# An adapter projection with a routed expert layer on one core: first slot's rows, expert loads and shares put in another order

## The chip, the cores and the metric

One Trainium2 chip, one of its cores. The time is device microseconds (us) of the whole program on that core; lower is better. "Span" is the time from the first to the last instruction of one profiled execution.

## What is computed

```python
# x: 32 x 32 x 256, so 1024 tokens of 256 features; 8 adapters of rank 16; 8 experts of 704 hidden features
H = einsum('btd,od->bto', x, W)                     # projection, plus a low-rank term
xa = einsum('btd,brd->btr', x, A[adapter_idx])
c = H + einsum('btr,bor->bto', xa, Bm[adapter_idx]) * scalings[adapter_idx]
logits = c @ w_gate.T
weights = softmax_integer(logits)                   # fixed-point table softmax over the 8 experts
top_w, top_i = top_k(weights, 2); top_w /= top_w.sum()
out = sum over e of combine[:, e] * ((silu(c @ w1[e].T) * (c @ w3[e].T)) @ w2[e].T)
return x + out
```

## The kernel before, in words

Each token goes to two experts. The kernel sorts the 2048 (token, choice) pairs by expert into **slots** of 128 rows, each slot for one expert: 23 slots (`SLOTS`). A slot takes three **items** (`STEPS`), so the main loop has 69 items (`ITEMS`); item i belongs to slot i // 3, and j = i % 3. All matmuls are float32 split in a high and a low part.

**Start.** TensorE (PE) makes the conditioned rows c (`conditioned`, `base`, `low_rank`, c_bank; ACT's `c_copy` takes them out and stores them to HBM as cond_rows, semaphore `c_stored`), the logits, and from VectorE's (DVE) top-2 picks the **ranks** of each token in its expert (in the tile `xt`). DVE turns ranks into positions (`pos_i`), into one-hot tables (`hot_r`, `hot_s`, `tok_s`), into `picks` (the one-hot matrix of slot 0), and into a table of slots (`words`). PE then multiplies `tok_s` by `hot_r` (16 matmuls, line 1113) for `src_i`, the token of each row of each slot, and `picks` by c (line 1122) for the rows of slot 0, feature-first in `xt`. ACT splits that (`slot_hi(0)`, line 567) and DVE subtracts (`slot_lo(0)`, line 870).

**Rows of the other slots.** POOL issues indirect DMAs: `send(t)` (line 474, two per token tile t, 16 in all) scatters c rows into slot_rows in HBM; `gather(s)` (line 457) fetches slots 1 to 3 straight from cond_rows by `src_i` (semaphore `rows_in[s]`). Order on POOL: `EARLY_TILES` = 2 tiles sent (4 DMAs), then a wait for `src_ready` and `c_stored`, three gathers, then the other 12 sends. When all 16 have landed (`c_sent`), SP loads slots 4 to 22 from slot_rows.

**Weights.** An expert has three pieces (`PIECES`: 512, 896 and 640 KB) and two 64 KB tails, five DMAs on SP's queue (`raw_weights`). ACT copies each piece to its high part (`expert_hi`), and DVE (experts 0 and 1, line 861, `expert_lo`) or POOL (the others, line 463) subtracts for the low part. Experts 0, 2, 4 to 7 pass through one buffer `raw`: a piece of the next may be loaded when `raw_free[k]` or `w_ready` says that the one before is used up. Experts 1 and 3 have buffers of their own (`stage`, `raw_low`). SP's order: expert 0, zeros into slot_rows, expert 1, then a wait for `xt_done` and for `rows_in[1]`, expert 2, expert 3, the slot loads.

**Main loop.** For item i PE runs `gate_up(i)` (lines 1163, 1172: six matmuls into `gu`), at j = 1 `turn_slot(s+1)` (line 1143, transposes the next slot's rows; for slots 1 to 3 it waits for `rows_in`), `turn_hidden(i-1)` (line 1179), `down(i-2)` (lines 1196 to 1204). ACT makes the silu and the high part, DVE `hidden(i)` (lines 878, 883, 885), `slot_lo`, `hidden_lo(i-1)` (line 893), `slot_out` (line 899). After `gate_up(0)` PE also runs `where_rows_belong` (24 matmuls, lines 1129, 1132), and DVE at item 0 `expert_lo(1, 1)` and `destinations` (lines 841 to 853). At item 7 ACT waits for `c_sent` before it copies `expert_hi(3, 1)`, because that buffer lies under the rows that are sent.

**Shares.** The exponentials of the softmax are a polynomial (`poly`, lines 779 to 785, nine DVE instructions), computed before DVE waits for the ranks. `weights_of_choices` makes the shares in four parts at items 50 to 53; ACT stores them at item 54, and POOL gathers those of the last three slots (`DIRECT` = 3) behind `scatter(15)`.

**End.** The first 20 slots go out by indirect scatter and come back; the last three are joined by matmuls (`join`, line 1220, four output banks `b`). After the transposes of `turn_sent` (line 1231), PE waits for `y_out` = 23 and runs for each bank the low and the high matmul of the last slot, then DVE adds x (line 970) and SP stores.

Of the kernel before, what the change touches and what calls it, by code (L numbers as in the profile page):

```python
# [5 lines left out]
P = 128  # L6
TOKENS = 1024
DIM = 256
KC = DIM // P
# [59 lines left out]
EARLY_TILES = 2  # L69
# [7 lines left out]
SHARES_AT = ITEMS - 19  # L77
SHARES_BEHIND = 15
# [22 lines left out]
def moe_kernel(nc, x_dram, pack_dram, idx_dram, w_dram, wtail_dram, comb_dram, out_dram):  # L101
# [4 lines left out]
    with ExitStack() as ctx:  # L106
# [245 lines left out]
        turned_logits = ht[0][:, 0:2 * TILES * EXPERTS]  # L352
        rank_cols = TILES * EXPERTS
# [5 lines left out]
        def _(sp):  # L359
# [200 lines left out]
        def _(act):  # L560
# [93 lines left out]
            for i in range(ITEMS + 1):  # L654
# [15 lines left out]
                if i == SHARES_AT + 4:  # L670
# [11 lines left out]
        def _(dve):  # L682
# [96 lines left out]
            chain(nc.vector.tensor_scalar(full(poly), full(z), EXP_POLY[0], None, ALU.mult))  # L779
            for c in EXP_POLY[1:-1]:  # L780
                chain(nc.vector.scalar_tensor_tensor(full(poly), full(poly), c, full(z), ALU.add, ALU.mult))
            chain(nc.vector.tensor_scalar(full(poly), full(poly), EXP_POLY[-1], -0.5, ALU.add, ALU.add))
            chain(nc.vector.tensor_scalar(full(poly), full(poly), ROUND_POSITIVE, ROUND_POSITIVE,
                                          ALU.add, ALU.subtract))
            chain(nc.vector.tensor_reduce(rs[:, total, :], by_tile(full(poly)), AX_X, ALU.add))


            dve.wait_ge(ranks_done, 1)
            chain(nc.vector.tensor_scalar(filled[:, :], xt[:, rank_cols:rank_cols + EXPERTS], 1.0 / P,
# [7 lines left out]
            chain(nc.vector.tensor_tensor(by_tile(full(other)), by_tile(xt[:, 0:rank_cols]),  # L797
                                          base_of[:, :].unsqueeze(1).broadcast_to([P, TILES, EXPERTS]), ALU.add))

            beside(nc.vector.scalar_tensor_tensor(first_pos[:, :], by_tile(full(other))[:, :, 0], 1.0,  # L800
                                                  picked[:, 0:TILES, 0], ALU.add, ALU.mult))
# [17 lines left out]
            nc.vector.tensor_tensor(picks, row_no[:, :].unsqueeze(1).broadcast_to([P, TILES, P]),  # L819
# [498 lines left out]
```

## Time and profile before

| | us |
|---|---|
| median of 3 runs | 210.71 (209.34, 210.71, 211.83) |
| the profiled execution | 209.63 |
| its span | 207.5 |
| PE busy | 196.3 (95%) |
| DVE busy | 105.8 (51%) |
| ACT busy | 82.8 (40%) |
| POOL busy | 136.4 (66%) |
| TensorE clock granted, mean | 0.988 of 2.4 GHz |

The span lies 2.1 us under the profiled execution's own time. Timelines are read as "start, length, engine, line, operation, tiles", with the idle time before an instruction and what ended it in brackets; for an instruction merged with others (x4) the start is that of the first. The ends of matmuls are modelled, and successive ones overlap, so distances between starts are the safer reading.

### The profile page before, as it was taken

How to read it: one execution, taken by the hardware profiler on the slowest of the kernel's cores; microseconds unless marked ns; L12 is line 12 of the kernel's file. 1: busy time of each engine (PE TensorE's matmuls, PEld its weight loads, DVE VectorE, ACT ScalarE, POOL GpSimd, SP SyncE). 2: the span in 40 equal slices, each digit the busy share in tenths (PEclk: the TensorE clock that was granted, in tenths of full speed). 3: DMA queues.
4: the chain of work that ended last, by engine and by line, in shares of the span. 5: the costliest groups of instructions: out<-in, count | busy, mean ns of one | idle time of the engine just before them, and what ended most of it. 6: DMA issues, size and time to landing. Idle time of an engine off the chain costs nothing.

```text
span 207.5 us, 3939 instructions
## 1 busy us (share of the span) xinstructions
PE 196.3 (95%) x1241; PEld 173.1 (83%) x1241; DVE 105.8 (51%) x305; ACT 82.8 (40%) x225; POOL 136.4 (66%) x116
## 2 busy tenths in 40 slices
PE   7699998799989999999999999999999999999990
PEld 6487987589878998899889888989888988888880
DVE  0578899955243453345435443544365434456632
ACT  2566582349572333243333333333323432355400
POOL 8200086877999959999999999994144375494000
PEclk9799999999999999999999999999999999999998
DMA  5999991999489981364455445004211212066005
GB/s 139 409 364 350 314 351 55 301 380 409 151 275 336 357 321 26 109 205 152 130 181 174 130 123 206 28 25 153 77 51 51 69 39 76 28 193 211 3 0 204
DMA packets 23330, 37.12 MB, mean 179 GB/s; under 512 B 2096, under 2 KB 17712, under 8 KB 23184
## 3 DMA queue, kind: packets, MB, share of 16 engines
q1 hardware_dynamic: 19680, 30.15, 43.4%
q0 software_dynamic: 1968, 5.12, 7.0%
q10 hardware_dynamic: 1664, 1.61, 2.4%
q8 instruction: 12, 0.20, 0.4%
q14 instruction: 6, 0.05, 0.1%
HBM read 25.45 MB, written 11.41 MB: 178 GB/s over the span
## 4 chain that ended last, share of the span: by engine, by line
PE 77%; DVE 9%; DMA 4%; POOL 3%; ACT 3%; issue 2%; DVEq 0%; SPq 0%; POOLq 0%
PE gu L1163 25%; PE gu L1172 12%; PE ya L1202 7%; PE ht L1179 7%; PE ya L1203 6%; PE ya L1204 6%; DMA x<-x_t 3%; POOL slot_rows L474 3%; PE xt L1143 2%; PE gu L1220 2%; PE xt L1122 2%; DVE w_all L861 2%; ACT w_all L567 1%; PE ya L1197 1%; PE ya L1196 1%
## 5 line engine op out<-in xcount | busy, mean ns | idle before, releaser
L1163 PE MATMUL gu<-w_all,xs_hi 128*128 (+2 forms) x276 | 70.2, 376 | 0.5 <-issue 0.5
L878 DVE TENSOR_TENSOR hid<-gu,sg 128x256 f32<-128x256 f32 x46 | 19.5, 425 | 64.6 <-ACT sg L624 64.6
L1163 PEld LDWEIGHTS gu<-w_all,xs_hi 128*128 128x128 f32 x276 | 46.5, 188 | 4.7 <-issue 0.7
L463 POOL TENSOR_TENSOR w_all<-raw,w_all 128x1024 fp32r<-128x1024 f32 (+2 forms) x15 | 46.8, 3132 | 0.1
L624 ACT ACTIVATE sg<-gu 128x256 f32<-128x256 f32 x46 | 17.6, 384 | 72.8 <-PE gu L1172 72.7
L1172 PE MATMUL gu<-w_all,xs_lo 128*128 (+1 forms) x138 | 40.5, 374 | 0.0
L1202 PE MATMUL ya<-w_all,h_hi 128*128 (+1 forms) x115 | 38.3, 333 | 0.4 <-DVE h_lo L893 0.4
L493 POOL DMA_INDIRECT expert_rows<-rows,dst_i x20 | 19.8, 988 | 22.4 <-DVE hid L878 12.5
L474 POOL DMA_INDIRECT slot_rows<-c_rows,pos_i x16 | 17.3, 1081 | 23.8 <-DVE pos_i L808 19.2
L1203 PE MATMUL ya<-w_all,h_hi 128*128 (+1 forms) x115 | 32.7, 285 | 0.0
L1204 PE MATMUL ya<-w_all,h_lo 128*128 (+1 forms) x115 | 32.2, 280 | 0.0
L893 DVE TENSOR_TENSOR h_lo<-ht,h_hi 128x256 fp32r<-128x256 f32 x69 | 28.6, 414 | 1.0 <-ACT h_hi L567 1.0
L1172 PEld LDWEIGHTS gu<-w_all,xs_lo 128*128 128x128 f32 x138 | 25.6, 188 | 3.8
L1179 PE MATMUL ht<-ident,hid 128*128 128x128 f32 x138 | 26.4, 273 | 1.7 <-DVE hid L878 1.0
L567 ACT ACTIVATE h_hi<-ht 128x256 fp32r<-128x256 f32 x69 | 26.8, 389 | 2.3 <-PE ht L1179 2.3
L1179 PEld LDWEIGHTS ht<-ident,hid 128*128 128x128 f32 x138 | 18.5, 140 | 6.4 <-DVE hid L878 1.3
L1202 PEld LDWEIGHTS ya<-w_all,h_hi 128*128 128x128 f32 x115 | 21.6, 188 | 2.4 <-issue 1.3
L1203 PEld LDWEIGHTS ya<-w_all,h_hi 128*128 128x128 f32 x115 | 21.8, 189 | 0.2
L1204 PEld LDWEIGHTS ya<-w_all,h_lo 128*128 128x128 f32 x115 | 21.7, 189 | 0.0
L522 POOL CAST w_all<-raw 128x1024 fp32r<-128x1024 f32 (+2 forms) x12 | 16.7, 1398 | 2.8 <-DMA raw<-expert_weights 2.8
L628 ACT ACTIVATE sg<-gu 128x128 f32<-128x128 f32 x23 | 6.4, 276 | 21.7 <-PE gu L1172 21.7
L883 DVE TENSOR_TENSOR hid<-gu,sg 128x128 f32<-128x128 f32 x23 | 6.7, 291 | 16.2 <-ACT sg L629 16.2
(194 smaller groups left out, 279.5 us busy)
## 6 DMA issues: line engine op xcount, KB each, us to landing
raw<-expert_weights SPq DMA_DIRECT2D x6, 896.0 KB, 6.4
raw<-expert_weights SPq DMA_DIRECT2D x6, 640.0 KB, 5.7
raw<-expert_weights SPq DMA_DIRECT2D x6, 512.0 KB, 4.1
slot_rows<-zeros SPq DMA_DIRECT2D x1, 2432.0 KB, 15.8
expert_rows<-zeros SPq DMA_DIRECT2D x1, 2048.0 KB, 14.0
rows<-expert_rows SPq DMA_DIRECT2D x8, 256.0 KB, 4.4
rows<-slot_rows SPq DMA_DIRECT2D x1, 1152.0 KB, 8.6
cond_rows<-c_rows ACTq DMA_DIRECT2D x4, 256.0 KB, 4.5
```

The costliest lines, as they stand in the source:

```text
L463: return nc.gpsimd.tensor_tensor(lo_part(e, cols), from_raw(e)[:, cols], as_f32(hi_part(e, cols)), ALU.subtract)
L474: nc.gpsimd.indirect_dma_start(out=xs_dram[:, :], out_offset=bass.IndirectOffsetOnAxis(ap=pos_i[:, j:j + 1], axis=0), in_=c_rows[:, t, :], ...
L493: nc.gpsimd.indirect_dma_start(out=y_dram[:, :], out_offset=bass.IndirectOffsetOnAxis(ap=dst_i[:, s:s + 1], axis=0), in_=rows[:, s, :], in ...
L567: return nc.scalar.activation(out, in_, ACT.Copy)
L878: nc.vector.tensor_tensor(hid[i % HBUFS][:, :].rearrange("p (a b) -> p a b", b=P), bank[:, :].rearrange("p (a k b) -> p a k b", k=2, b=P)[ ...
L893: nc.vector.tensor_tensor(h_lo[i % HBUFS][:, :], ht[i % 2][:, 0:2 * P], as_f32(h_hi[i % HBUFS][:, :]), ALU.subtract).then_inc(h_lo_ready, 1)
L1163: nc.tensor.matmul(out, stay_hi[:, kc * P:(kc + 1) * P], moving(at, part + first + kc * P, n), start=kc == 0 and part == HI_COLS, stop=False)
L1172: last = nc.tensor.matmul(out, stay_lo[:, kc * P:(kc + 1) * P], moving(at, first + kc * P, n), start=False, stop=kc == KC - 1)
L1179: last = nc.tensor.transpose(ht[i % 2][:, q * P:(q + 1) * P], hid[i % HBUFS][:, q * P:(q + 1) * P], ident[:, :])
L1202: nc.tensor.matmul(out, stay_hi, w_l, start=j == q == 0, stop=False)
L1203: nc.tensor.matmul(out, stay_hi, w_h, start=False, stop=False)
L1204: last = nc.tensor.matmul(out, stay_lo, w_h, start=False, stop=False)
```

## The change

- **DVE, start.** The nine polynomial instructions leave the start. Behind the wait for the ranks the first two instructions are now `first_pos` and `picks`, taken straight from the ranks of expert 0 (its base is zero); positions, one-hot tables and the slot table follow. The copy to `src_i` is no longer between them: it stands in front of `expert_lo(0, 2)`, behind `slot_lo(0)`, with its wait for `src_done`. `destinations` moves from item 0 to item 1, behind `hidden(1)`.
- **PE, start.** Ranks are made in `ht[0]` instead of `xt`. The 16 matmuls for `src_i` leave their place ahead of the picks and become `tokens_of_rows`, behind `gate_up(0)`; `where_rows_belong` moves behind `gate_up(1)`.
- **POOL.** `EARLY_TILES` is 4: eight sends ahead of the gathers.
- **SP.** Expert 2 is loaded right behind expert 1, without the waits for `xt_done` and `rows_in[1]`; expert 3 keeps `xt_done`, and each of its pieces waits until the same piece of expert 2 has landed.
- **Shares.** Six parts at items 47 to 52 (the polynomial in parts 0 to 2), stored at item 53, gathered behind `scatter(12)`.
- **End.** The order of high and low is turned in `join`; for banks 0 and 1 the high matmul of the last slot stands ahead of the wait for `y_out` = 23.

```diff
-EARLY_TILES = 2
+EARLY_TILES = 4
-SHARES_AT = ITEMS - 19
-SHARES_BEHIND = 15
+SHARES_AT = ITEMS - 22
+SHARE_PARTS = 6
+SHARES_BEHIND = 12
...
+        ranks = ht[0]
...
+                    if e == STAGED_LOW:
+                        sp.wait_ge(raw_in[k], RAW_LOADS[k] * (turn_of(STAGED + 1) + 1))
                     sp.dma_start(from_raw(e)[:, cols], w_dram[e, :, cols]).then_inc(landed[k], 16)
...
             raw_weights(1)
+            raw_weights(2)
             sp.wait_ge(xt_done, 1)
-            sp.wait_ge(rows_in[1], 16)
-            raw_weights(2)
             raw_weights(STAGED_LOW)
...
-            chain(nc.vector.tensor_scalar(full(poly), full(z), EXP_POLY[0], None, ALU.mult))
...
             dve.wait_ge(ranks_done, 1)
+            chain(nc.vector.scalar_tensor_tensor(first_pos[:, :], by_tile(ranks[:, 0:rank_cols])[:, :, 0], 1.0,
+                                                 picked[:, 0:TILES, 0], ALU.add, ALU.mult))
+            nc.vector.tensor_tensor(picks, row_no[:, :].unsqueeze(1).broadcast_to([P, TILES, P]),
+                                    first_pos[:, :].unsqueeze(2).broadcast_to([P, TILES, P]),
+                                    ALU.is_equal).then_inc(picks_ready, 1)
...
-            dve.wait_ge(src_done, 1)
-            nc.vector.tensor_copy(src_i[:, :], ht[1][:, src_at:src_at + SLOTS + 1]).then_inc(src_ready, 1)
...
             expert_lo(0, 1).then_inc(raw_free[1], 1)
             slot_lo(0)
+            dve.wait_ge(src_done, 1)
+            nc.vector.tensor_copy(src_i[:, :], ht[1][:, src_at:src_at + SLOTS + 1]).then_inc(src_ready, 1)
             expert_lo(0, 2)
             expert_tail_lo(0).then_inc(w_ready, 1)
             expert_lo(1, 0)
...
                 if i == 0:
                     expert_lo(1, 1)
+                if i == 1:
                     destinations()
...
                 if i == 0:
+                    tokens_of_rows()
+                if i == 1:
                     where_rows_belong()
...
             for t in range(TILES):
                 turn_sent(t)
+            pe.wait_ge(y_hi_ready, DIRECT)
+            for b in range(KC):
+                join_part(b, DIRECT - 1, y_hi)
             pe.wait_ge(y_out, SLOTS)
             for b in range(KC * HALVES):
-                join(b, DIRECT - 1, last=True).then_inc(joined, 1)
+                if b >= KC:
+                    join_part(b, DIRECT - 1, y_hi)
+                join_part(b, DIRECT - 1, y_lo, last=True).then_inc(joined, 1)
```

## Rows read from the trace of the kernel before

**Rows 1.** Waits of PE: engine, line, waited for, total us, times, longest

```profile
PE ht L1179 <- DVE hid L878: 1.0, 1, 1.0
PE ht L1179 <- DVE hid L885: 0.8, 1, 0.8
```

**Rows 2.** Timeline of PE, 21 to 45 us: start, length, instruction, idle before

```profile
21.19 0.35 PE L1099 MATMUL xt<-picked,ones 128*128 128x64 f16 x8
...
27.78 1.19 PE L1113 MATMUL ht<-tok_s,hot_r 128*128 128x24 f16 x16 [0.41 <-DVE tok_s L816]
28.91 3.84 PE L1122 MATMUL xt<-logits,c_rows 128*128 128x128 f32 x32
33.27 1.16 PE L1163 MATMUL gu<-w_all,xs_hi 128*128 128x512 f32 x4 [0.52 <-issue]
...
34.74 1.22 PE L1129 MATMUL ya<-hot_s,hot_r 128*128 128x24 f16 x16
...
37.77 0.38 PE L1143 MATMUL xt<-ident,rows 128*128 128x128 f32 x2
...
40.38 0.44 PE L1179 MATMUL ht<-ident,hid 128*128 128x128 f32 x2 [0.96 <-DVE hid L878]
41.24 0.36 PE L1202 MATMUL ya<-w_all,h_hi 128*128 128x256 f32 x1 [0.42 <-DVE h_lo L893]
```

**Rows 3.** Timeline of DVE, 17 to 47 us

```profile
23.57 0.17 DVE L789 TENSOR_SCALAR filled<-xt 128x8 f32<-128x8 f32 x1
...
27.64 1.22 DVE L819 TENSOR_TENSOR logits<-row_no,first_pos 128x1024 f32<-128x1024 f32 x1
...
30.84 2.01 DVE L861 TENSOR_TENSOR w_all<-raw,w_all 128x1792 fp32r<-128x1792 f32 x1
...
33.54 1.48 DVE L861 TENSOR_TENSOR w_all<-raw,w_all 128x1280 fp32r<-128x1280 f32 x1
...
40.57 0.41 DVE L893 TENSOR_TENSOR h_lo<-ht,h_hi 128x256 fp32r<-128x256 f32 x1
```

**Rows 4.** Timeline of ACT, 20 to 62 us

```profile
28.57 3.07 ACT L567 ACTIVATE w_all<-rows 128x1792 fp32r<-128x1792 f32 x2 [0.44 <-ACT c_rows L567]
32.79 0.38 ACT L567 ACTIVATE xs_hi<-xt 128x256 fp32r<-128x256 f32 x1 [1.15 <-PE xt L1122]
...
55.53 1.70 ACT L567 ACTIVATE w_all<-raw_low 128x1792 fp32r<-128x1792 f32 x1 [1.86 <-DMA slot_rows<-c_rows,pos_i]
```

**Rows 5.** Timeline of POOL, 20 to 66 us: sends (L474) and gathers (L457)

```profile
25.96 1.30 POOL L474 DMA_INDIRECT slot_rows<-c_rows,pos_i  x1 [19.23 <-DVE pos_i L808]
...
30.12 0.96 POOL L474 DMA_INDIRECT slot_rows<-c_rows,pos_i  x1 [0.30 <-issue]
32.27 1.45 POOL L457 DMA_INDIRECT rows<-cond_rows,src_i  x1 [1.19 <-DMA cond_rows<-c_rows]
```

**Rows 6.** Timeline of SP's queue: the issue that had waited for gather 1

```profile
35.52 1.28 SPq L372 DMA_DIRECT2D raw<-expert_weights  x3
```

**Rows 7.** The gathers' line (L457): time from issue to landing

```profile
DMA to landing us min/median/max: 5.5/6.4/7.4
```

**Rows 8.** Busy by stretch: us, PE, PEld, DVE, ACT, POOL, clock, DMA share, GB/s

```profile
39.00:42.00 3.00, 1.62 (x11) 1.09 (x10) 2.93 (x13) 0.77 (x3) 2.39 (x3) 1.00 1.02 336
...
150.00:154.00 4.00, 4.00 (x28) 3.62 (x26) 2.70 (x10) 1.14 (x6) 1.94 (x2) 1.00 0.16 54
```

**Rows 9.** The chain that ended last, its end: start, length, engine, tile, line

```profile
200.66 0.47 PE gu L1220 x2
201.22 1.89 DVE raw L970 x3
```

**Rows 10.** Busy by stretch near the start, columns as in rows 8

```profile
5.40:6.70 1.30, 0.01 (x2) 0.01 (x1) 0.45 (x2) 0.94 (x2) 1.30 (x11) 1.00 1.01 368
...
7.90:9.30 1.40, 1.40 (x3) 1.13 (x4) 1.25 (x5) 0.45 (x1) 0.00 (x0) 0.50 1.06 436
9.30:10.80 1.50, 1.50 (x7) 1.27 (x6) 0.74 (x2) 0.61 (x1) 0.00 (x0) 0.50 0.98 410
```

More of the change, by code:

```diff
@@ L669, in _ @@
                     expert_hi(3, i - 6)
-                if i == SHARES_AT + 4:
+                if i == SHARES_AT + SHARE_PARTS:
                     act.wait_ge(weight_ready, 1)
@@ L796, in _ @@
             chain(nc.vector.tensor_reduce(base_of[:, :], based[:, :, :], AX_X, ALU.add))
-            chain(nc.vector.tensor_tensor(by_tile(full(other)), by_tile(xt[:, 0:rank_cols]),
+            chain(nc.vector.tensor_tensor(by_tile(full(other)), by_tile(ranks[:, 0:rank_cols]),
                                           base_of[:, :].unsqueeze(1).broadcast_to([P, TILES, EXPERTS]), ALU.add))
-            beside(nc.vector.scalar_tensor_tensor(first_pos[:, :], by_tile(full(other))[:, :, 0], 1.0,
-                                                  picked[:, 0:TILES, 0], ALU.add, ALU.mult))
             chain(nc.vector.tensor_tensor(masked[:, :, :], mask[:, :, :],
@@ L922, in weights_of_choices @@
                                                   ALU.mult))
-                if part == 1:
+                if part == 4:
                     chain(nc.vector.tensor_reduce(weight[:, :],
@@ L1094, in _ @@
             pe.wait_ge(picked_ready, 1)
-            nc.tensor.matmul(xt[:, 0:rank_cols], before[:, :], picked[:, 0:TILES, :].rearrange("p t e -> p (t e)"),
+            nc.tensor.matmul(ranks[:, 0:rank_cols], before[:, :], picked[:, 0:TILES, :].rearrange("p t e -> p (t e)"),
                              start=True, stop=False, skip_group_check=True)
@@ L1098, in _ @@
                 cols = (TILES + 1 - d) * EXPERTS
-                last = nc.tensor.matmul(xt[:, d * EXPERTS:(TILES + 1) * EXPERTS], ones[:, :],
+                last = nc.tensor.matmul(ranks[:, d * EXPERTS:(TILES + 1) * EXPERTS], ones[:, :],
                                         picked[:, 0:TILES + 1 - d, :].rearrange("p t e -> p (t e)")[:, 0:cols],
@@ L1108, in _ @@
             conditioned(3)
-            pe.wait_ge(hot_ready, 1)
-            for j in range(CHOICES):
-                last = nc.tensor.matmul(ht[1][:, src_at:src_at + SLOTS + 1], hot_r[:, :, j], tok_s[:, :, j],
-                                        start=j == 0, stop=j == CHOICES - 1)
-            last.then_inc(src_done, 1)
             pe.wait_ge(picks_ready, 1)
@@ L1124, in _, with tokens_of_rows @@
             last.then_inc(xt_done, 1)
+            def tokens_of_rows():
+                pe.wait_ge(hot_ready, 1)
+                for j in range(CHOICES):
+                    last = nc.tensor.matmul(ht[1][:, src_at:src_at + SLOTS + 1], hot_r[:, :, j], tok_s[:, :, j],
+                                            start=j == 0, stop=j == CHOICES - 1)
+                last.then_inc(src_done, 1)
             def where_rows_belong():
@@ L1215, in slot_code, with join_part, join @@
                 return code, pe.snap(((code + (RING_SHIFT - 1)) & (RING - 1)) * SLOT_COLS)
-            def join(b, l, first=False, last=False):
+            def join_part(b, l, part, first=False, last=False):
                 h, c = b // KC, b % KC
-                for part in (y_lo, y_hi):
-                    ins = nc.tensor.matmul(gu[b][:, :], part[:, l, c * P:(c + 1) * P], hot_out[:, l, tok_of(h)],
-                                           start=first and part is y_lo, stop=last and part is y_hi,
-                                           skip_group_check=True)
-                return ins
+                return nc.tensor.matmul(gu[b][:, :], part[:, l, c * P:(c + 1) * P], hot_out[:, l, tok_of(h)],
+                                        start=first, stop=last, skip_group_check=True)
+            def join(b, l, first=False):
+                join_part(b, l, y_hi, first=first)
+                join_part(b, l, y_lo)
             def turn_sent(t):
```

28 lines of the change are left out of this document (15 added, 13 removed).

## The prediction

> **What bounds the kernel now.** I read the waits of PE first. From the first matmul to the last, only a handful of waits show, and the two largest behind the start are 1.0 and 0.8 us on the hidden tile [rows 1]. From `down(0)` at 41.24 to the end PE has no other wait than that 0.8, so the main loop is PE's own work and everything that ends `down(0)` later or earlier moves the end by as much. Then I read the timelines of the engines between 20 and 45 us. The reader is to see who ends last at each place. `gate_up(0)` at 33.27 stands behind ACT's `slot_hi(0)` at 32.79, which waited 1.15 us for the picks' matmuls on PE [rows 2, 4]. From there DVE is the bound: it runs from 33.54 to 40.57 without a pause through `expert_lo(0, 2)`, its tail, `expert_lo(1, 0)`, `hidden(0)`, `expert_lo(1, 1)`, `destinations`, `hidden(1)`, `slot_lo(1)` to `hidden_lo(0)` [rows 3], while PE waits 0.96 us for `hidden(1)` and 0.42 us for that `h_lo` [rows 2]. The 0.8 us wait comes later: ACT stood 1.86 us until 55.53 for the last send to land, behind which its next silu was queued [rows 4]. Last, the chain that ended last: PE's joins run straight into DVE's additions [rows 9].
>
> **DVE's start.** The ranks end at 21.54 [rows 2], but `filled`, the first instruction that needed them, started at 23.57 [rows 3], because the nine polynomial instructions stood before it. Now `first_pos` starts at about 21.6. It takes some 0.2 us (its neighbours take 0.17 to 0.25) and `picks` 1.22 [rows 3], so the picks are ready at 23.0 instead of 28.86, and `filled` starts at 23.0, about 0.55 earlier. The positions, and with them POOL's first send, come 0.6 earlier: 25.35 for 25.96 [rows 5]. `expert_lo(0, 1)` gains this and the picks' 1.2 and starts at 29.0 for 30.84, ending at 31.0.
>
> **PE and ACT up to gate_up(0).** PE was free at 27.78 less 0.41, 27.37, and ran the 16 `src_i` matmuls (1.19) before the picks [rows 2]. Now it goes straight to the picks' 3.84 us [rows 2] and ends at 31.2 instead of 32.75. ACT does not gain all of it: expert 1's last two pieces end at 28.57 + 3.07 = 31.64 [rows 4], and `slot_hi(0)` is queued behind them. It starts at 31.65 for 32.79, a gain of 1.14, and `gate_up(0)` at 32.1.
>
> **The wait that is added on DVE.** `tokens_of_rows` now runs behind `gate_up(0)`, which takes 34.74 - 33.27 = 1.47 [rows 2]: 33.6, and 1.19 more is 34.8. DVE has done `slot_lo(0)` at 32.5 and now stands for `src_done` until 34.8. Before, the copy cost it no wait. Queued behind it are `expert_lo(0, 2)` and all the work listed above. With 0.15 for the copy, `expert_lo(0, 2)` starts at 35.0 instead of 33.54, 1.45 later. The instructions from there to `hidden_lo(0)` are the same, `destinations` only moving behind `hidden(1)`, so 40.57 - 33.54 = 7.03 us go by as before [rows 3]; `down(0)` starts at 42.7 for 41.24. **This is +1.45**: the 1.14 gained on slot 0's rows is lost, and the wait of 2.3 less what was gained is paid. Where the stall goes: PE, no longer held at `hidden(1)` by `destinations`, waits for `h_lo(0)` instead.
>
> **POOL.** Eight sends go first. Four took 30.12 - 25.96 = 4.16 to the start of the fourth and then 0.96 + 0.30 each [rows 5], so gather 1 starts at 25.35 + 4.16 + 4 x 1.26, about 35.8, for 32.27; `src_ready` (35.0) is just in time, and `c_stored` (before 32.27 [rows 5]) has 3.5 us to spare. Gather 1 landed at most 3.2 us after its start, since SP, which waited for it, issued at 35.52 [rows 6]. The other two took 5.5 and 7.4 [rows 7], with ten DMAs of experts 2 and 3 in flight. So it lands at 39.0, 41.3 or 43.2. PE arrives at `turn_slot(1)` at 34.8 + (37.77 - 34.74) = 37.85 [rows 2] and waits. From there to `down(0)` it needs 39.42 - 37.77 = 1.65 for its own work and about 0.45 for `turn_hidden(1)` [rows 2], 2.1 in all, so a landing up to 40.6 costs nothing beyond DVE's delay. I take 3.2 to 4.8, because only expert 2's third piece and tails are issued near it (next part): **0**, with +2.6 (43.2 + 2.1 - 42.7) as the other end. The 16 sends and three gathers together start 0.6 earlier and lose the 1.19 wait [rows 5], so `c_sent` comes at 53.7 for 55.53, and ACT, 1.45 late, reaches its wait at 53.67 + 1.45 = 55.1. The wait is gone, and with it PE's 0.8: **-0.8**. It would stay only if the sends took 1.4 us longer in all.
>
> **SP.** Expert 2's first piece goes right behind expert 1's tails, the second waits for `raw_free[1]` (31.0), the third and the tails for `w_ready` 1 (35.0 + 1.48 + tail, 36.8); expert 3's five DMAs follow, the third piece and the tails at about 43. Queued behind on SP are only the slot loads, which wait for 53.7 anyway. The first 512 KB cost 1.6 us at the 336 GB/s of the saturated stretch [rows 8], in front of c's stores, which have 3.5 us to spare: **0**, at most what `c_stored` would run over.
>
> **Shares.** Nine polynomial instructions, some 2.2 us, go into items 47 to 49. In the stretch that holds shares today DVE is busy 2.70 of 4.00 and PE 4.00 of 4.00 [rows 8]; a part adds at most about 0.9 us to an item of 2.3. POOL's share gathers come earlier and the scatters behind them catch up. **0**; without the cover at most some 0.2 in each of six items.
>
> **End.** PE is still in the transposes when `y_out` comes, so nothing waits there to be filled: two joins take 0.47 and DVE follows [rows 9]. Now three matmuls stand before the first `joined` and DVE's additions run back to back: **+0.23**. The turned order in `join` moves no work.
>
> **The sum.** 1.45 - 0.8 + 0.23 = +0.9 on the profiled execution's 209.63 (span 207.5 and 2.1 around it), 210.5. That execution lies 1.1 below the median of the runs, 210.71; the four times together have a mean of 210.4, and I put the forecast on that: **211.3**.
>
> **Rivals.** *Gather 1 late.* If it takes 5.5 to 7.4 us as its successors did [rows 7], `turn_slot(1)` holds PE, and `down(0)` starts at 43.4 to 45.3: 212.0 to 213.9. It decides from a landing at 40.6 on. For it: eight sends ahead in its queue, expert pieces beside it; against it: half the bytes of before at that moment.
>
> *The clock falls.* At 5.40 to 6.70 PE was idle 1.29 of 1.30 us, and from 7.90 to 10.80 its clock was 0.50, the 1.2 GHz level [rows 10]; before the loop it now idles at 31.2 to 32.1, from 37.85 to 39 or later and again before 42.7. Half rate for 2.9 us costs up to 1.45: 212.7. Against it: the 0.96 and 0.42 waits of before went by at 1.00 [rows 2, 8]. The Trainium skill (TensorE: Matmul & The Clock Gate, "HAM oscillation — how this bites in real kernels") describes just this, a matmul engine that waits for a DMA and begins its next work at half rate; the trace shows it at 7.90, and by that rule the sum would be this rival's.
>
> *DVE's wait is hidden (the other side).* If `src_done` comes by 33.4, or the chain behind it turns out not to hold `down(0)`, the 1.14 of `gate_up(0)` comes through: -1.14 - 0.8 + 0.23 = -1.7, 208.7; and if PE's 0.96 and 0.42 go too [rows 2], -3.1, 207.3. For it: `hidden(1)` no longer stands behind `destinations`. Against it: DVE had no idle time in that chain [rows 3].
>
> **Chances.** Forecast 0.53 (its own range 210.0 to 212.4, the runs' scatter), late gather 0.20, clock 0.10, hidden wait 0.17. The range that leaves out 0.2 goes from 208.4 to 213.6. Over 1% faster (about what a measurement of this kernel can tell from no change) is below 208.3: most of the hidden wait and a little scatter, 0.15. Over 1% slower is above 212.5: most of the late gather, half of the clock, the forecast's upper end, 0.27. The rest, 0.58, is within 1%.
>
> **What would show it.** `slot_hi(0)` at 31.65 directly behind ACT's pieces; DVE idle about 2.3 us before the `src_i` copy at 34.8; `expert_lo(0, 2)` at 35.0; gather 1 at 35.8 and `turn_slot(1)` between 39 and 40.6; `down(0)` at 42.7; no ACT wait for sends near 55; three joins before the first addition. I am wrong if `down(0)` starts before 41.24, if `turn_slot(1)` starts after 40.6, if the clock shows 0.50 between 32 and 46, or if PE waits again inside the loop, above all at items 47 to 52.

## The result

| | before | changed |
|---|---|---|
| median of 10 runs each, us | 211.75 (209.34 to 213.75) | 213.48 (211.63 to 214.73) |
| profiled execution, us | 209.63 | 214.64 |
| its span, us | 207.5 | 212.5 |
| PE busy, us | 196.3 | 197.4 |
| TensorE clock granted, mean | 0.988 | 0.968 |

The ratio is 1.0128, with a 95% interval from 1.0080 to 1.0176: the change made the kernel slower. The runs of the kernel before lie at two levels, near 210 and near 213.7 us, and all ratios here are taken against the lower; by the two medians of the table the change costs 0.8%. The forecast was 211.3 and no change; 213.48 lies at the upper end of the range and inside the rival "Gather 1 late" (212.0 to 213.9). The profiled execution is one of the slowest of the changed kernel's (mean clock 0.968; most of the others show 0.976 to 0.984).

Waits of PE in the changed kernel (engine, line, waited for, total us, times, longest). The two waits of [rows 1] are gone and one that before did not have stands in their place:

```profile
PE xt L1152 <- DMA rows<-cond_rows,src_i: 7.1, 1, 7.1
```

Timeline of PE in the changed kernel, columns as in [rows 2]: the picks, `gate_up(0)`, `tokens_of_rows`, `turn_slot(1)`, `down(0)`.

```profile
27.15 3.74 PE L1123 MATMUL xt<-logits,c_rows 128*128 128x128 f32 x32
31.95 1.16 PE L1172 MATMUL gu<-w_all,xs_hi 128*128 128x512 f32 x4 [1.06 <-issue]
...
33.42 1.21 PE L1131 MATMUL ht<-tok_s,hot_r 128*128 128x24 f16 x16
...
44.73 0.69 PE L1152 MATMUL xt<-ident,rows 128*128 128x128 f32 x2 [7.06 <-DMA rows<-cond_rows,src_i]
...
47.84 0.56 PE L1211 MATMUL ya<-w_all,h_hi 128*128 128x256 f32 x1
```

`gate_up(0)` comes 1.32 us sooner than before, `down(0)` 6.6 us later (41.24 before). All of that lies between 37 and 48. The chain that ended last, in that stretch of the changed kernel (start, length, what), shows what held it:

```profile
35.82 1.26 POOL slot_rows L478
37.08 0.30 issue
37.39 7.30 DMA rows<-cond_rows,src_i
44.69 0.04 issue
44.73 0.69 PE xt L1152 x2
```

So gather 1 set the time: it began at 37.39, straight behind the eighth send, and was 7.30 us under way. Timeline of POOL, columns as in [rows 5]: the first, fourth and eighth send, gather 1 and 2.

```profile
25.24 1.31 POOL L478 DMA_INDIRECT slot_rows<-c_rows,pos_i  x1 [18.51 <-DVE pos_i L806]
...
29.41 2.31 POOL L478 DMA_INDIRECT slot_rows<-c_rows,pos_i  x1 [0.30 <-issue]
...
35.82 1.26 POOL L478 DMA_INDIRECT slot_rows<-c_rows,pos_i  x1 [0.30 <-issue]
37.39 1.20 POOL L461 DMA_INDIRECT rows<-cond_rows,src_i  x1 [0.30 <-issue]
38.89 1.93 POOL L461 DMA_INDIRECT rows<-cond_rows,src_i  x1 [0.30 <-issue]
```

And busy time by stretch, columns as in [rows 8]:

```profile
36.00:39.00 3.00, 1.67 (x25) 1.57 (x24) 3.00 (x5) 0.39 (x1) 2.39 (x3) 0.98 0.56 149
39.00:42.00 3.00, 0.00 (x0) 0.00 (x0) 2.23 (x10) 0.00 (x0) 2.69 (x2) 0.50 0.92 311
42.00:45.00 3.00, 0.27 (x2) 0.27 (x2) 0.00 (x0) 0.00 (x0) 2.08 (x4) 0.50 0.89 348
45.00:48.00 3.00, 3.00 (x13) 2.90 (x13) 0.85 (x2) 0.96 (x4) 2.39 (x3) 0.50 1.01 382
```

The reader is to see three things in these rows: the DMA engines carry 311 to 348 GB/s just while 128 KB of slot rows are waited for; PE is at 0.00 for a whole stretch; and when PE starts again, fully busy from 45 to 48, the clock still stands at 0.50, the 1.2 GHz level. Before, the stretch 39 to 42 held 1.62 us of matmuls at 1.00 [rows 8].

From the first send to `down(0)` the working had 42.7 - 25.35 = 17.35 us, and it took 47.84 - 25.24 = 22.6. The 5.25 too much are three terms: gather 1 started 12.15 us behind the first send instead of 10.45 (+1.7); it flew 7.3 us where 4.8 would have cost nothing (+2.5); and from `turn_slot(1)` to `down(0)` went 3.11 us instead of 2.1 (+1.0). The experiments take these three one by one.

### The profile page after: what moved, and what is told of

Same layout as the page of the kernel before. It is cut to its first block, busy times and chain, and to the rows that moved or that the text cites. A ratio compares the mean times of both kernels' runs of the same rounds, so it can differ in the third digit from the quotient of the medians.

```text
span 212.5 us, 3940 instructions
## 1 busy us (share of the span) xinstructions
PE 197.4 (93%) x1241; PEld 175.1 (82%) x1241; DVE 106.2 (50%) x305; ACT 82.9 (39%) x225; POOL 136.7 (64%) x116
## 4 chain that ended last, share of the span: by engine, by line
PE 83%; DMA 6%; POOL 3%; ACT 3%; issue 2%; DVE 1%; ACTq 0%; DVEq 0%; SPq 0%
PE gu L1172 27%; PE gu L1181 13%; PE ya L1211 8%; PE ht L1188 7%; PE ya L1212 7%; PE ya L1213 6%; DMA rows<-cond_rows,src_i 3%; POOL slot_rows L478 3%; DMA x<-x_t 3%; PE xt L1152 2%; PE gu L1228 2%; PE gu L1043 1%; PE ya L1206 1%; PE ya L1205 1%; ACT w_all L571 1%
## 5 line engine op out<-in xcount | busy, mean ns | idle before, releaser
L1172 PEld LDWEIGHTS gu<-w_all,xs_hi 128*128 128x128 f32 x276 | 47.2, 190 | 5.1 <-issue 1.2
L478 POOL DMA_INDIRECT slot_rows<-c_rows,pos_i x16 | 17.8, 1111 | 23.1 <-DVE pos_i L806 18.5
L1211 PEld LDWEIGHTS ya<-w_all,h_hi 128*128 128x128 f32 x115 | 21.9, 191 | 1.7 <-issue 0.5
L1188 PEld LDWEIGHTS ht<-ident,hid 128*128 128x128 f32 x138 | 19.0, 143 | 4.1
L1212 PEld LDWEIGHTS ya<-w_all,h_hi 128*128 128x128 f32 x115 | 22.1, 192 | 0.2
L1152 PE MATMUL xt<-ident,rows 128*128 128x128 f32 x44 | 8.7, 279 | 7.1 <-DMA rows<-cond_rows,src_i 7.1
```

What stands on the lines that cost most here:

```text
L478: nc.gpsimd.indirect_dma_start(out=xs_dram[:, :], out_offset=bass.IndirectOffsetOnAxis(ap=pos_i[:, j:j + 1], axis=0), in_=c_rows[:, t, :], ...
L1172: nc.tensor.matmul(out, stay_hi[:, kc * P:(kc + 1) * P], moving(at, part + first + kc * P, n), start=kc == 0 and part == HI_COLS, stop=False)
L1188: last = nc.tensor.transpose(ht[i % 2][:, q * P:(q + 1) * P], hid[i % HBUFS][:, q * P:(q + 1) * P], ident[:, :])
L1211: nc.tensor.matmul(out, stay_hi, w_l, start=j == q == 0, stop=False)
L1212: nc.tensor.matmul(out, stay_hi, w_h, start=False, stop=False)
```

## The experiments

In the table "start" is gather 1's start and "down(0)" that matmul's, both behind the kernel's own first send; that takes out a shift at the very start, where some profiles show a clock of 0.50 and some 1.00 around 8 to 11 us. Against "before" it has a shift of its own: there the first send starts 4.42 us behind the end of the ranks, in every kernel with the change 3.74 to 3.75 us, so behind the ranks the others stand 0.67 us better than the last column says. "Flight" is from gather 1's start on POOL to its landing, or to PE's start where PE waited for it; POOL's own issue is in it, 2.00 us in "two tiles" and "both back" and 1.0 to 1.2 us in the other changed kernels. "Wait" is PE's for it. "Both back", "no hold" and "tokens first" rest on four runs or fewer, "subtract moved" on two.

| kernel | ratio, 95% interval | start | flight | wait | down(0) |
|---|---|---|---|---|---|
| before | 1 | 6.31 | at most 3.3 | 0 | 15.28 |
| changed | 1.0128 [1.0080, 1.0176] | 12.15 | 7.3 | 7.1 | 22.60 |
| two tiles | 1.0071 [1.0040, 1.0102] | 10.24 | 6.2 | 3.7 | 19.58 |
| expert 2 back | 1.0048 [1.0012, 1.0084] | 12.17 | 3.0 | 2.8 | 18.28 |
| both back | 1.0171 [1.0110, 1.0233] | 10.28 | 3.8 | 1.2 | 17.39 |
| expert 3 back | 1.0074 [1.0039, 1.0110] | 12.49 | 5.4 | 5.1 | 21.03 |
| no hold | 1.0114 [1.0044, 1.0184] | 12.26 | 6.7 | 6.4 | 22.08 |
| tokens first | 1.0212 [1.0158, 1.0267] | 13.99 | 5.9 | 8.1 | 22.92 |
| subtract moved | 1.0184 [1.0126, 1.0243] | 12.17 | 6.3 | 6.1 | 21.64 |
| PE busy until landing | 1.0084 [1.0053, 1.0115] | 12.28 | 5.9 | 0 | 20.48 |
| combined | 0.9837 [0.9783, 0.9891] | 8.25 | 3.6 | 0.5 | 14.61 |

### Place and load, apart and together

Theory: gather 1 is late because of its place behind eight sends and because of expert 2's pieces beside it. Rival: DVE's added wait, as forecast, is what holds `down(0)`, and gather 1 only hides it. Two tiles ahead again:

```diff
-EARLY_TILES = 4
+EARLY_TILES = 2
```

> The changed kernel with EARLY_TILES back at 2: four sends ahead of the gathers instead of eight. In the changed kernel gather 1 started at 37.39 us and landed 7.3 us later, at 44.73, and PE waited 7.1 us for it. Theory Q (what delays it is its place behind the sends on POOL): gather 1 starts at about 35.1, right behind src_ready (34.8), lands within 3.2 to 4.8 us (38.3 to 40), PE waits less than 2.2 us, the clock stays at 1.00 between 36 and 51 us, down(0) at 42.7 as DVE's chain allows; ratio to before 0.995 to 1.005. Theory B (expert 2's and 3's pieces beside it in the DMA engines): it still takes 7.3 us and lands at 42.4, PE waits 4.5 us and the clock falls; ratio 1.005 to 1.012.

Expert 2 back behind gather 1:

```diff
-            raw_weights(2)
             sp.wait_ge(xt_done, 1)
+            sp.wait_ge(rows_in[1], 16)
+            raw_weights(2)
             raw_weights(STAGED_LOW)
```

> The changed kernel with expert 2 loaded again behind xt_done and the landing of gather 1, as in the kernel before (expert 3 still held). No expert piece is in the DMA engines when gather 1 flies. Theory Q: gather 1 still starts behind eight sends, at 36 to 37.4, and its packets stand behind theirs; landing 40 to 42, PE waits 2 to 4 us. Theory B: it starts at about 36, lands 3.2 us later at 39.2, PE waits less than 1.5 us, clock 1.00, ratio to before 0.995 to 1.005.

And both edits:

> Both of the above: EARLY_TILES 2 and expert 2 behind gather 1. Both theories: gather 1 starts at about 35.1 and lands at 38.3, PE waits about 0.5 us for it, and what is left is the wait of DVE for src_done: down(0) at 42.7 against 41.24 in the kernel before. With the wait of ACT for the sends gone or not (0.8 us), the ratio to before is 0.998 to 1.007. If down(0) comes at 41.5 or earlier, the step of the prediction that DVE's wait costs 1.45 us is wrong.

Neither theory has it alone. The start follows the place (12.2 with eight sends ahead; 10.2 to 10.3 with four, where gather 1 stands for `src_i`) and the flight follows the load (3.0 and 3.8 with expert 2 back, 6.2 and 7.3 without; expert 3 stands behind expert 2 on SP's queue and so is back too). With both back PE waits 1.2 us for gather 1 and then for DVE, which is the forecast's own picture; timeline of PE, both back:

```profile
38.35 0.44 PE L1153 MATMUL xt<-ident,rows 128*128 128x128 f32 x2 [1.25 <-DMA rows<-cond_rows,src_i]
...
41.66 0.35 PE L1212 MATMUL ya<-w_all,h_hi 128*128 128x256 f32 x1 [1.38 <-DVE h_lo L887]
```

But that kernel is no faster, at 1.0171, where 0.998 to 1.007 was expected. Its `down(0)` comes 2.1 us later behind the first send than before, and 1.43 later behind the ranks (21.13 for 19.70), which is the forecast's +1.45. More was given back on POOL: with four sends ahead, gather 1 stood waiting for `src_i`, which the change makes later, and all twelve sends behind it with it. Timelines of POOL and of ACT, both back:

```profile
34.55 2.00 POOL L462 DMA_INDIRECT rows<-cond_rows,src_i  x1 [3.81 <-DVE src_i L947]
```

```profile
57.21 1.70 ACT L572 ACTIVATE w_all<-raw_low 128x1792 fp32r<-128x1792 f32 x1 [3.14 <-DMA slot_rows<-c_rows,pos_i]
```

ACT's wait for the last send, 1.86 us in [rows 4], has become 3.14, and PE's behind it 2.2 instead of 0.8. Behind that wait the clock fell, where [rows 1]'s wait of 0.8 left it at 1.00; busy time by stretch, both back:

```profile
60.00:63.00 3.00, 3.00 (x13) 2.44 (x12) 0.80 (x3) 1.47 (x4) 3.00 (x2) 0.64 0.97 324
```

So the place of `tokens_of_rows` costs on POOL what it doesn't cost on PE. Eight sends ahead do not take ACT's wait away by themselves. In the changed kernel SP's slot loads, which wait for the last landing, start at 54.03. With expert 2 back the last send is issued as early (51.70, for 51.61), and yet ACT stands until 57.36, and PE 0.8 us behind it. Timelines of SP's queue, changed kernel, and of ACT, expert 2 back:

```profile
54.03 2.01 SPq L396 DMA_DIRECT2D rows<-slot_rows  x4
```

```profile
57.36 1.70 ACT L572 ACTIVATE w_all<-raw_low 128x1792 fp32r<-128x1792 f32 x1 [1.83 <-DMA slot_rows<-c_rows,pos_i]
```

Expert 3's pieces are then issued from 44.09 to 50.67, beside the last sends, instead of from 38.37 to 44.86; that they slow the sends is argued, no run takes it apart. With two tiles and the early loads ACT stands too (1.97 us), so the wait went only with both parts of the change.

### Which pieces lengthen the flight

```diff
-                    if e == STAGED_LOW:
-                        sp.wait_ge(raw_in[k], RAW_LOADS[k] * (turn_of(STAGED + 1) + 1))
```

> The changed kernel without the three waits that hold expert 3's pieces until expert 2's have landed. Its third piece and tails go out at about 39.5 instead of 44.5. Theory B (expert pieces in the DMA engines lengthen gather 1's flight): 640 KB and the tails more in flight while gather 1 is, which lands 0 to 2 us later than in the changed kernel (44.7 to 46.7); ratio to before 1.013 to 1.022. If only POOL's queue counts: landing and time of the changed kernel.

```diff
             sp.wait_ge(xt_done, 1)
+            sp.wait_ge(rows_in[1], 16)
             raw_weights(STAGED_LOW)
```

> The changed kernel with only expert 3 put back behind the landing of gather 1 on SP's queue; expert 2 is loaded early as in the change. Theory that gather 1's flight is lengthened by the pieces that are issued after it (expert 3's, one microsecond behind its start): flight 3.0 to 4.5 us instead of 7.3, turn_slot(1) 15.2 to 16.7 us behind the first send (19.5 in the changed kernel), ratio 1.000 to 1.006. Rival, the pieces of expert 2 that are under way by then are what lengthens it: flight 5.5 us or more, turn_slot(1) 17.6 us or more behind the first send, ratio 1.009 or above.

Holding expert 3's pieces until expert 2's have landed makes no difference that was measured: without the hold start, flight and ratio are the changed kernel's. With expert 3 put back behind gather 1, the flight is 5.4 us, between the two expectations. Against 3.0 in "expert 2 back", where neither expert's pieces fly beside it, 2.4 us are then expert 2's (its third piece and tails are issued until just ahead of gather 1), and the remaining 0.5 to 1.9, up to the 5.9 to 7.3 of the kernels that load both early, are expert 3's. Each of these flights is that of one profile. The larger share belongs to what was already on SP's queue.

### DVE's wait for the tokens

```diff
+            tokens_of_rows()
             for i in range(ITEMS + 2):
...
                 if i == 0:
-                    tokens_of_rows()
```

> The changed kernel with the 16 src_i matmuls moved from behind gate_up(0) to right behind the picks, ahead of gate_up(0). src_i is copied at about 32.4 instead of 34.67 and expert_lo(0, 2) starts at 32.5 instead of 34.77, so DVE's wait of 2.36 us is gone. Theories Q and B: gather 1 still starts at 37.4 behind the eight sends and lands at 44 to 45; PE waits for it until then, and the time is that of the changed kernel within 0.3 per cent. Theory D (DVE's chain sets down(0)): down(0) comes 2.3 us earlier, ratio to before about 1.002.

With the tokens' matmuls straight behind the picks, DVE's wait is gone, and the kernel is no faster: 0.8% above the changed kernel, where at most 0.3% was expected, with intervals that overlap. That settles that DVE did not set `down(0)` in the changed kernel. It also brought the question of the next part: `src_i` is early, the eight sends are the same, and yet gather 1 starts 13.99 us behind the first send instead of 12.15.

### What makes a send long

A send of 0.96 us takes up to 2.31. I first put that down to the load on the DMA engines. But the lengths have a pattern. In the changed kernel the fourth send ends at 31.72, the eighth at 37.08 and gather 2 at 40.82; DVE's wide subtracts of `expert_lo` that they began beside end at 30.88, 36.25 and 39.99. The distances are 0.84, 0.83 and 0.83. Timeline of DVE in the changed kernel, the first and the last of the three (the second is shown further down):

```profile
28.87 2.01 DVE L854 TENSOR_TENSOR w_all<-raw,w_all 128x1792 fp32r<-128x1792 f32 x1
...
37.98 2.01 DVE L854 TENSOR_TENSOR w_all<-rows,w_all 128x1792 fp32r<-128x1792 f32 x1
```

Before, gathers 1 and 2 end 0.87 and 0.83 behind such an instruction, and the traces of the other kernels show 0.82 to 0.88 each time. Theory: DVE's instruction, both inputs of which lie in SBUF, holds POOL until it ends. Two kernels test that. The first cuts the subtracts into halves:

```diff
-                return nc.vector.tensor_tensor(lo_part(e, cols), from_raw(e)[:, cols], as_f32(hi_part(e, cols)),
-                                               ALU.subtract)
+                half = (cols.start + cols.stop) // 2
+                for c in (slice(cols.start, half), slice(half, cols.stop)):
+                    last = nc.vector.tensor_tensor(lo_part(e, c), from_raw(e)[:, c], as_f32(hi_part(e, c)),
+                                                   ALU.subtract)
+                return last
```

> The changed kernel with each DVE instruction of expert_lo cut into two halves (the same columns, twice as many instructions of half the length). In every trace so far a send or gather that POOL began during such an instruction ended 0.82 to 0.87 us behind that instruction's end: in the changed kernel the fourth send at 31.72 behind 30.88, the eighth at 37.08 behind 36.25, gather 2 at 40.82 behind 39.99. Theory that DVE's instruction, whose two inputs both lie in SBUF, holds POOL's issue until it ends: the halves let POOL in after 1.0 us instead of 2.0, so the fourth send takes 1.3 to 1.4 us instead of 2.31, and gather 1 starts 10.9 to 11.3 us behind the first send instead of 12.15. Its flight of 7.3 us stays, so down(0) comes about 1 us sooner and the ratio is 1.007 to 1.010. Rival, the sends are long because the DMA engines are full: the fourth takes 2.3 us again, gather 1 starts 12 us or more behind the first send, ratio 1.012 or 1.013.

This missed: the fourth send took 2.37 us. The two halves follow each other without a gap (28.22 to 30.30), and the send ends at 31.14, 0.84 behind the second; POOL was not let in between. The ratio was 1.0130 [1.0054, 1.0205]. The pattern held, but the test could not tell the rivals apart. The second moves the subtract instead:

```diff
-            expert_lo(0, 1).then_inc(raw_free[1], 1)
             slot_lo(0)
+            expert_lo(0, 1).then_inc(raw_free[1], 1)
```

> The changed kernel with expert_lo(0, 1) behind slot_lo(0) instead of ahead of it, so that its 2.01 us lie in DVE's wait for src_done. Theory that DVE's two-input instruction holds POOL's issue: the long send moves with it. The fourth send, beside which DVE now does nothing wide, takes 0.96 to 1.0 us instead of 2.31; the send that begins during the moved instruction (the seventh, about 8 us behind the first) ends 0.82 to 0.87 us behind that instruction's end and takes 1.5 to 2.0 us. Gather 1 starts 11.8 to 12.2 us behind the first send, since one long send is exchanged for another, and the time is the changed kernel's (ratio 1.010 to 1.015). Rival, the fourth send is long because of what the DMA engines carry: it stays at 2.3 us.

Timelines of POOL (fourth and seventh send) and of DVE (the moved subtract), and the stretch by engines:

```profile
29.71 0.96 POOL L478 DMA_INDIRECT slot_rows<-c_rows,pos_i  x1 [0.30 <-issue]
...
33.51 1.87 POOL L478 DMA_INDIRECT slot_rows<-c_rows,pos_i  x1 [0.30 <-issue]
```

```profile
32.52 2.02 DVE L854 TENSOR_TENSOR w_all<-raw,w_all 128x1792 fp32r<-128x1792 f32 x1
```

```profile
28.00:31.00 3.00, 3.00 (x29) 3.00 (x27) 1.20 (x6) 2.56 (x3) 2.08 (x4) 1.00 1.05 392
```

The long send moved with the subtract. The fourth takes 0.96 us while the DMA engines carry 392 GB/s (DMA share 1.05; 389 in the changed kernel), and the seventh ends at 35.38, 0.84 behind 34.54, though from 33 to 35 they carry only 122 and 41 GB/s. The load is refuted, and DVE's hold shown. That it takes two inputs in SBUF is less sure: one place speaks for it, `slot_lo(0)`, whose subtract has an input in PSUM and ran from 31.89 to 32.32 in the changed kernel; the send that began beside it at 32.02 took its 0.96 us. DVE's hold explains the start: in the changed kernel two sends ahead of gather 1 are 1.35 and 0.30 us too long, 1.65 of the 1.7. With the tokens first, DVE runs its subtracts without a break and holds four (2.30, 1.92, 1.16 and 1.96 us). The ratio of this kernel, 1.0184, rests on two runs, and is a little above what was expected; its `down(0)` is not later than the changed kernel's. The Trainium skill (SBUF — State Buffer, "Who interferes with whom") says that a DVE instruction with two SBUF inputs contends with a GpSimd instruction that reads SBUF, though it also tells of a probe in which a `tensor_tensor` did not stall DMA; for POOL's indirect sends these runs agree with the former, with 0.82 to 0.88 us from DVE's end to the send's.

### What the clock costs by itself

Zero matmuls that add nothing to the result keep PE busy ahead of `turn_slot(1)`, first 16 of them, then 27:

```diff
+                if i == 1:
+                    for _ in range(27):
+                        nc.tensor.matmul(xt[:, :], zeros[:, :], wide_zeros, start=True, stop=True)
                 if j == 1 and s + 1 < SLOTS:
                     turn_slot(s + 1)
```

> The changed kernel with 16 matmuls on zeros (512 columns each, result overwritten) between where_rows_belong and turn_slot(1), some 3.5 to 6.5 us of work in the 7.1 us in which PE waits for gather 1. Theory C (part of the loss is the clock, which fell to 0.50 behind that wait): the granted clock stays at or near 1.00 when turn_slot(1) starts, the stretch from turn_slot(1) to down(0) takes about 2.0 us instead of 47.84 - 44.73 = 3.1, gate_up(3) follows sooner, and the time falls by 1.5 to 2.1 us against the changed kernel, ratio to before about 1.004. If the clock costs nothing: gather 1 lands as before and the time is that of the changed kernel (1.013) or longer.

> The changed kernel with 27 matmuls of zeros (128x512) on PE ahead of turn_slot(1); they add nothing to the result. The 16 of before took 3.90 us, so 27 take about 6.6 and cover the wait until gather 1 lands (6.4 to 7.1 us of waiting so far). Theory that the clock's fall is a separate price: with no idle PE ahead of turn_slot(1) the clock stays at 1.00 between 42 and 48, turn_slot(1) to down(0) takes 2.1 us instead of 3.1 and down(0)'s own matmuls run at full rate, so the time falls by 1.0 to 1.8 us against the changed kernel, to a ratio of about 1.004 to 1.009. Rival, the fall is no separate price (it is made up for later, or what follows waits for something else): ratio 1.011 to 1.013 as the changed kernel's.

The 16 took only 3.90 us. PE then stood 2.35 us, the clock fell to 0.64 from 42 to 45 all the same, `turn_slot(1)` to `down(0)` took 3.11 us again, and the ratio was 1.0132 [1.0058, 1.0206]: too short to test anything. The 27 last until gather 1 has landed; timeline of PE and busy time by stretch:

```profile
36.77 6.40 PE L1259 MATMUL xt<-zeros 128*128 128x512 f32 x27
43.01 0.38 PE L1152 MATMUL xt<-ident,rows 128*128 128x128 f32 x2
...
44.85 0.36 PE L1211 MATMUL ya<-w_all,h_hi 128*128 128x256 f32 x1
```

```profile
42.00:45.00 3.00, 3.00 (x19) 2.54 (x18) 0.76 (x2) 0.96 (x5) 2.39 (x3) 1.00 1.04 387
45.00:48.00 3.00, 3.00 (x21) 2.69 (x22) 2.88 (x7) 1.14 (x5) 2.39 (x3) 1.00 0.97 327
```

The clock stays at 1.00, and `turn_slot(1)` to `down(0)` takes 1.84 us where the changed kernel took 3.11: 1.27 us that the fall costs, in the trace. The time points the same way (1.0084 for 1.0128), but the two intervals overlap, and in this profile gather 1 also flew 5.9 us instead of 7.3. In the trace, then, the fall is a price of its own on top of the wait.

### A version without the three

Two tiles ahead, expert 2 back, the tokens' matmuls behind the picks (so that `src_i` is early again), the joins as before, and ACT's copies of expert 3 two items later, so that no work of ACT stands behind the wait for the sends:

```diff
-                if 6 <= i < 9:
-                    if i == 7:
+                if 8 <= i < 11:
+                    if i == 9:
...
-                    expert_hi(3, i - 6)
+                    expert_hi(3, i - 8)
```

> The changed kernel with what the first four runs point to: EARLY_TILES 2, expert 2 loaded behind gather 1, the src_i matmuls right behind the picks, expert 3's copies on ACT at items 8 to 10 (the wait for the sends at item 9 instead of 7), and the joins at the end in the order of before (two ahead of the first addition). The picks behind the ranks, the polynomial and the shares stay as changed. Expected: src_i ready at about 32, gather 1 starts at once and lands 3.2 to 3.8 us later, ahead of turn_slot(1) or less than 0.5 us after it; expert_lo(0, 2) some 0.9 us earlier than before against the logits; down(0) 0.7 to 0.9 us earlier; no wait of PE at items 7 to 9 (0.8 us); clock 1.00. Ratio to before 0.990 to 0.995. If the start does not set the time: 1.000.

It has the lowest median of the study, 207.10 us and 0.9837 [0.9783, 0.9891], better than was expected. Its waits of PE and two rows of PE's timeline:

```profile
PE xt L1153 <- DMA rows<-slot_rows: 1.2, 1, 1.2
...
PE ya L1212 <- DVE h_lo L887: 0.9, 1, 0.9
PE xt L1153 <- DMA rows<-cond_rows,src_i: 0.5, 1, 0.5
```

```profile
36.41 0.44 PE L1153 MATMUL xt<-ident,rows 128*128 128x128 f32 x2 [0.51 <-DMA rows<-cond_rows,src_i]
...
39.20 0.36 PE L1212 MATMUL ya<-w_all,h_hi 128*128 128x256 f32 x1 [0.86 <-DVE h_lo L887]
```

Gather 1 is almost in time, DVE ends last, as the forecast's working has it, and the clock was 1.00 throughout. The early picks, the later polynomial and the early `filled` are in it, and `down(0)` comes 1.34 us sooner behind the ranks than before (18.36 for 19.70). ACT's later copies alone were put into the kernel before:

> The kernel before with one edit: ACT copies expert 3 at items 8 to 10 instead of 6 to 8, so its wait for the sends stands at item 9. In the kernel before ACT waited 1.86 us there and PE 0.8 us for the hidden tile behind it. Expected if that 0.8 us is a loss to the end, as the prediction has it: no such wait, ratio to before 0.994 to 0.997. If POOL, which needs expert 3's copies next, gets them too late: a wait of PE for w_ready near slot 6 to 9 and no gain.

That gives 0.995 [0.9916, 0.9984], and PE is busy 3.00 of 3.00 us from 57 to 60, where it was 2.23 before. About 0.5 of the 1.6% is ACT's. No run takes the rest apart, but the two profiles show where it lies. The span is 2.5 us shorter: 1.34 are that start, 0.70 stand ahead of the ranks, where the profile before has a clock of 0.50 from 7.90 to 10.80 and this one 1.00, 0.8 are ACT's and about 0.9 fall behind DVE's first addition (see "End" below); the wait for the slot load takes 1.2 back.

What is left in the combined version is 1.2 us for the first slot load, which stands behind the last send. Two kernels tried to trade it: six sends ahead, and six sends with the halved subtracts.

> The combined version with three tiles (six sends) ahead of the gathers instead of two. In the combined version POOL stood 1.78 us before gather 1 and PE waited 1.2 us later (57 to 60) for the first slot load, which stands behind the last send. Theory that the place in POOL's queue moves the one against the other: two sends more take 2.5 us, 1.8 of it in the idle time, so gather 1 starts 0.7 later (33.5), turn_slot(1) at 37.1 to 37.5, within 0.5 us of what down(0) waits for anyway, and the last send lands about 1.8 sooner: the 1.2 us wait for the slot loads is gone. Time 206.0 to 206.8, ratio 0.977 to 0.982. Rival, the sends are slowed in the same stretch and gather 1's flight grows to 5 us or more: turn_slot(1) at 38.5 or later, down(0) 1 us or more later, ratio 0.985 or above.

> The combined version with six sends ahead of the gathers, and with expert_lo's instructions cut into halves. With six sends gather 1 started 10.28 us behind the first send, its fourth and sixth sends 2.31 and 1.93 us long behind DVE, PE stood 1.37 us, and the clock fell to half. Theory that DVE holds POOL: the two sends shrink to 1.2 to 1.4, gather 1 starts 8.6 to 9.2 behind the first send, turn_slot(1) waits 0.3 us or less, the clock stays at 1.00 between 36 and 42, down(0) comes 14.6 to 14.9 us behind the first send (16.3 with six sends), and the time is 206.0 to 206.8. Rival, the DMA engines hold the sends: all as with six sends, 207.4 to 208.0.

They gave 207.66 us (0.9885 [0.9839, 0.9930]) and 207.41 us (0.9888 [0.9849, 0.9928]): no gain. The wait for the slot load is gone, but with six sends PE stood 1.37 us for gather 1 and then ran at about half clock; busy time by stretch, six sends:

```profile
36.00:39.00 3.00, 1.63 (x9) 1.52 (x9) 2.72 (x11) 0.69 (x2) 2.63 (x2) 0.69 0.34 82
39.00:42.00 3.00, 3.00 (x16) 2.81 (x16) 1.50 (x6) 0.75 (x4) 2.23 (x3) 0.74 0.97 293
```

`down(0)` comes 16.30 us behind the first send instead of 14.61. Gather 1 did not fly longer (3.0 us), but its start came 10.28 us behind the first send and not 8.9 as expected, since DVE held the fourth and the sixth send (2.31 and 1.93 us); and the expectation had not counted the clock. With the halves it started at 9.78, the wait was 1.65, the clock 0.52 from 39 to 42, and `down(0)` came at 15.76; its fourth send took 2.37 us again.

## Why the prediction was wrong, point by point

- **DVE's start: right.** `first_pos` at 21.60, `picks` at 21.80 for 1.23 us, `filled` at 22.94 (worked out: 21.6, 1.22, 23.0), first send at 25.24 (25.35).
- **PE and ACT up to `gate_up(0)`: right.** `slot_hi(0)` at 31.49 straight behind ACT's two pieces (31.65), `gate_up(0)` at 31.95 (32.1). Timeline of ACT in the changed kernel; the 1.15 us of idle time in [rows 4] is gone:

```profile
28.51 3.07 ACT L571 ACTIVATE w_all<-rows 128x1792 fp32r<-128x1792 f32 x2 [0.44 <-ACT c_rows L571]
31.49 0.36 ACT L571 ACTIVATE xs_hi<-xt 128x256 fp32r<-128x256 f32 x1
```

- **The wait added on DVE: right in place and size, but not what ended last.** It stood 2.36 us (2.3) and went on at 34.77 (35.0); the next wait is the other one. "Both back", where gather 1 is no longer late, has the +1.45 (1.43 behind the ranks). Timeline of DVE:

```profile
34.67 0.18 DVE L946 CAST src_i<-ht 128x24 uint32<-128x24 f32 x1 [2.36 <-PE ht L1131]
34.77 1.48 DVE L854 TENSOR_TENSOR w_all<-raw,w_all 128x1280 fp32r<-128x1280 f32 x1
...
45.87 0.43 DVE L863 TENSOR_TENSOR xs_lo<-xt,xs_hi 128x256 fp32r<-128x256 f32 x1 [4.54 <-ACT xs_hi L571]
```

- **POOL: wrong; this is the step that failed.** "So it lands at 39.0, 41.3 or 43.2 ... I take 3.2 to 4.8 ... **0**." It landed at 44.69. Of the +5.25, its start has 1.7. (As printed, 25.35 + 4.16 + 4 x 1.26 is 34.55, the eighth send; 35.8 is right with five times 1.26, from the start of the fourth.) The working priced the sends at 1.26 each, from rows of sends that lay beside nothing wide on DVE, although [rows 5] had gather 1 at 1.45 us, next to DVE's `expert_lo(0, 1)` in [rows 3]. Its flight has 2.5: the working took 3.2 to 4.8 "because only expert 2's third piece and tails are issued near it"; these alone make it 5.4, and expert 3's, which it placed "at about 43" for the third and forgot for the first two, make it 5.9 to 7.3. The gathers' landing in the changed kernel, the row that answers to [rows 7], is all above what was taken:

```profile
DMA to landing us min/median/max: 7.3/7.7/9.2
```

- **The clock: its rival was right, and tied to the step above.** "If the clock shows 0.50 between 32 and 46" it does. It was priced at up to 1.45 us and given 0.10 as a case of its own; it cost 1.27, as a consequence of the late gather and not as an alternative to it. The Trainium skill (TensorE: Matmul & The Clock Gate, "HAM oscillation — how this bites in real kernels") told of a matmul engine that waits for a DMA and goes on at half rate; the trace agrees, with 0.50 from 39 to 48.
- **ACT's wait for the sends: right.** The sends had landed by 54.03 (53.7), ahead of the 55.1 at which the working had ACT ask for them; no wait for them is left on ACT, and none on the hidden tile on PE.
- **SP's order and the shares: right**, as far as the trace tells (what SP's pieces cost stands under POOL): no wait of PE inside the loop but the one for gather 1, and the shares cost nothing at items 47 to 52. The hold on expert 3's pieces does nothing that was measured.
- **End: right in the joins, with a gain that no term had.** Three joins ahead of the first addition, 206.53 to 207.34: 0.81 us, where [rows 9] has 0.56, so +0.25 (0.23). But from DVE's first addition to the end of the span go 5.16 us, for 6.28 before. It is 5.16 to 5.44 in every kernel with the change, the combined one with its old joins too, and 6.25 in the kernel before with ACT's later copies; which part of the change does it stays open. The rows of the chain's end in the changed kernel:

```profile
206.53 0.71 PE gu L1228 x3
...
207.34 1.29 DVE raw L978 x2
```

- **The sum.** The rival "Gather 1 late" had the place, the mechanism and nearly the price (212.0 to 213.9), with 0.20 as its chance. That its price holds is partly luck: `down(0)` came at 47.84, where it had 45.3 at the latest, and the end gave 1.1 back. Its "against it", half the bytes of before at that moment, was wrong: the stretch 39 to 42 carries 311 GB/s, for 336 in [rows 8].

## What to carry to other kernels

An indirect transfer that something waits for wants two things priced: its place in the issuing queue, with each issue ahead of it lengthened by a wide subtract that DVE runs beside it, and its flight, taken from rows with the same load on the DMA engines beside it. Weights that are loaded early are not free while a small transfer on the critical path is under way: order them behind its landing if the engine that wants them has time, and look at which transfers they then fly beside; here it was the last sends. And where PE is left standing for a transfer, price the half clock that can follow together with the wait; it is part of the same case.

## What the runs showed of the hardware

- A send or gather on POOL that begins beside a wide float32 subtract of DVE's `expert_lo` (128x1024 to 128x1792) ends 0.82 to 0.88 us behind it, whether the DMA engines carry 389 GB/s or 41: 0.96 us becomes up to 2.31. The one exception began 0.02 us behind the subtract (tokens first, 48.25 and 48.23): the send took 0.96 us, and the subtract 1.55 instead of 1.48. Two halves that follow each other without a gap held it as one in most places. Two sends got in between: one of six sends with halves began at 42.68 and took 1.07 us, beside halves from 42.10 to 43.65; one of the changed kernel with halves began at 48.50 and ended 0.10 us behind halves from 48.30 to 49.85. What decides that stays open.
- The flight of gather 1 (128 KB) is 2.8 to 3.8 us with no expert pieces beside it, 5.4 with expert 2's last pieces, and 5.9 to 7.3 with expert 3's too, each in one profile. The 3.8 has 2.00 us of POOL's issue in it, the 3.0 of "expert 2 back" 1.19.
- The clock shows below 1.00 behind every wait of PE for gather 1 of 1.37 us (six sends) and longer, and behind the wait of 2.16 us of "both back" at 57 to 60; behind 1.25 ("both back") and 0.51 us (combined) it shows 1.00. 1.37 and 1.25 lie too close for a rule. After the wait of 7.06 us it was still at 0.50 three us after PE had begun again.
